# A fused attention and memory-layer kernel: exponentials placed after the copies between turning and weighing, and four VectorE steps reordered

## What was changed

In every slot ScalarE's exponentials of the next unit come after the steps between turning and weighing, not ahead of them. For VectorE, the features (`rot`) of a tile come after a band and half of the second selection, and its normalization (`ln`) after a one-hot; `wo`, the product whose copy the sums of `store` read, is put one slot earlier. Before the features VectorE has one more drain.

```diff
--- before.py
+++ after.py
@@ -107,14 +107,14 @@
     units = [("rel", r + 2, h) for h in range(H1)] + [("pk", r - 1, h) for h in range(H2)]
     slots = [
         ([("band", r - 1, 5), ("top", r + 1, 0), ("top", r + 1, 1), ("lows", r, 0), ("hot", r, 0, 0)], [("mixT", r - 1, 4)]),
-        ([("top", r + 1, 2), ("top", r + 1, 3), ("hot", r, 0, 1)], [("build", r, 0, 0), ("mix", r - 1, 5)]),
+        ([("top", r + 1, 2), ("top", r + 1, 3), ("hot", r, 0, 1)], [("build", r, 0, 0), ("wo", r - 2), ("mix", r - 1, 5)]),
         ([("band", r, 0), ("next", r + 1, 0), ("next", r + 1, 1), ("next", r + 1, 2), ("hot", r, 0, 2)],
-         [("mixT", r - 1, 5), ("build", r, 0, 1), ("wo", r - 2)]),
+         [("mixT", r - 1, 5), ("build", r, 0, 1)]),
         ([("next", r + 1, 3), ("cand", r + 1), ("store", r - 2), ("hot", r, 0, 3)],
          [("turnv", r - 1), ("q", r + 3), ("build", r, 0, 2), ("mix", r, 0)]),
-        ([("rot", r + 3), ("band", r, 1), ("second", r + 1, 0)], [("build", r, 0, 3), ("mixT", r, 0)]),
+        ([("band", r, 1), ("second", r + 1, 0), ("rot", r + 3)], [("build", r, 0, 3), ("mixT", r, 0)]),
         ([("second", r + 1, 1), ("soft", r + 1), ("lows", r, 1), ("hot", r, 1, 0)], [("wout", r + 2), ("apply", r, 0), ("mix", r, 1)]),
-        ([("band", r, 2), ("ln", r + 2), ("hot", r, 1, 1)], [("mixT", r, 1), ("build", r, 1, 0)]),
+        ([("band", r, 2), ("hot", r, 1, 1), ("ln", r + 2)], [("mixT", r, 1), ("build", r, 1, 0)]),
         ([("pick", r + 1, 0), ("hot", r, 1, 2)], [("xT", r + 2), ("build", r, 1, 1), ("mix", r, 2)]),
         ([("band", r, 3), ("pick", r + 1, 1), ("hot", r, 1, 3)], [("pkq", r + 2), ("mixT", r, 2), ("build", r, 1, 2)]),
         ([("sim", r + 2), ("pick", r + 1, 2)], [("build", r, 1, 3), ("mix", r, 3)]),
@@ -141,9 +141,9 @@
             if begun:
                 order.append(("fill", units[n + 1]))
             order.append(("turn", u))
-            if begun:
-                order.append(("exp", units[n + 1]))
         order += between
+        if u and begun:
+            order.append(("exp", units[n + 1]))
         if u:
             order.append(("pv", u))
     return order
@@ -1057,6 +1057,7 @@
                     dve.wait_ge(scores_ready, at("s", plan.s[("rot", t)][-1][0] + 1))
                     dve.wait_ge(rot_in[t % 2], b * (NT // 2) * 16 + 16 * (t // 2) + 16)
                     stand(dve)
+                    dve.drain()
                     for kind in range(2):
                         ins = dve.tensor_tensor(
                             rot_prod[:, kind * 2 * H1 * P:(kind + 1) * 2 * H1 * P].rearrange("p (v h i) -> p v h i", v=2, h=H1),
```

## The program it belongs to

```python
h = concat([tok(x, W), txt], axis=1)            # (4, 1536, 64); patches, rfft, projection
h = h + attn(layernorm(h), ...)                  # 4 heads of 16, relative positions, full softmax
h = h + ffn(layernorm(h), ...)
# attn: content_score = (q + u) k^T; pos_score = rel_shift((q + v) p^T)
#       ctx = softmax((content_score + pos_score) / 8) v; out = ctx @ Wout + bout
# ffn:  product-key memory makes keys and values of every token, 8 heads of 64:
#       sim over 2 x 64 keys per head, top 16 of each; top 16 of the 16 x 16 sums; softmax
#       k, v = weighted sums of 16 gathered rows of keys_table, values_table
#       causal softmax attention over these k, v; out @ Wo
```

## Baseline

| | before |
|---|---|
| median of 3 runs | 6694.37 us (6689.61 to 6697.68) |
| profiled execution: time, span | 6688.44 us, 6686.4 us |
| mean granted clock of TensorE | 0.861 |
| TensorE busy | 5209.3 us (78%) |
| VectorE busy | 4559.3 us (68%) |
| ScalarE busy | 2781.5 us (42%) |
| GpSimd busy | 4412.8 us (66%) |
| chain that ended last | PE 33%, POOL 24%, DVE 15%, issue 14%, ACT 7%, DVEq 5% |

### Its profile

One profiled execution on the slowest core, in us unless ns is written; L12 is line 12 of the kernel. 1 busy time (PEld: TensorE's weight loads), 2 busy tenths in 40 slices (PEclk: granted clock), 3 DMA queues, 4 the chain that ended last, 5 costly groups with the idle time before them and its releaser, 6 DMA issues.

```text
span 6686.4 us, 150729 instructions
## 1 busy us (share of the span) xinstructions
PE 5209.3 (78%) x47144; PEld 4055.7 (61%) x47144; DVE 4559.3 (68%) x16861; ACT 2781.5 (42%) x8051; POOL 4412.8 (66%) x4629
## 2 busy tenths in 40 slices
PE   5557777888887777888788777888888787788877
PEld 1235666666665666666666556666666666666656
DVE  1367777777766777777677677777776677777752
ACT  0023344444444434444444343444444444444434
POOL 0007777776666677777666677777766677777774
PEclk8667888988998878888899888888988877898988
DMA  5213323323232333332222323332322232332331
GB/s 105 51 25 86 99 80 92 94 79 89 78 89 72 86 89 86 93 89 81 80 84 73 87 79 92 93 85 85 95 74 73 83 93 79 92 93 82 88 91 49
DMA packets 298019, 554.00 MB, mean 83 GB/s; under 512 B 115573, under 2 KB 119669, under 8 KB 296693
## 3 DMA queue, kind: packets, MB, share of 16 engines
q0 software_dynamic: 149024, 308.58, 17.6%
q1 hardware_dynamic: 148214, 235.64, 11.6%
HBM read 535.73 MB, written 8.13 MB: 81 GB/s over the span
## 4 chain that ended last, share of the span: by engine, by line
PE 33%; POOL 24%; DVE 15%; issue 14%; ACT 7%; DVEq 5%; DMA 1%; SPq 0%; ACTq 0%; POOLq 0%
POOL union L508 24%; PE ps L761 6%; PE ps L656 5%; PE ps L628 4%; ACT union L856 4%; PE ps L611 3%; PE ps L780 2%; DVE rowpart L1094 2%; PE ps L640 2%; DVEq L1097 2%; PE ps L535 2%; PE ps L801 1%; PE ps L746 1%; PE ps L624 1%; DVE scratch_v L1169 1%
## 5 line engine op out<-in xcount | busy, mean ns | idle before, releaser
L508 POOL DMA_INDIRECT union<-in_kv,index x4608 | 4399.1, 955 | 1887.4 <-issue 1616.9
L864 ACT ACTIVATE union<-ps 128x512 f32<-128x512 f32 (+3 forms) x1344 | 676.7, 551 | 1460.3 <-PE ps L640 1453.4
L856 ACT ACTIVATE union<-ps,rowmax 128x512 f32<-128x512 f32 (+3 forms) x1344 | 850.2, 645 | 663.8 <-DVE rowmax L1098 455.3
L1094 DVE TENSOR_REDUCE rowpart<-ps 128x1 f32<-128x512 f32 (+3 forms) x1216 | 729.3, 643 | 232.5 <-PE ps L628 194.8
L656 PE MATMUL ps<-union,v 128*64 128x128 f32 (+1 forms) x9600 | 649.6, 320 | 244.8 <-ACT spread L894 187.6
L640 PEld LDWEIGHTS ps<-ident,union 128*128 128x128 f32 x4800 | 590.1, 147 | 284.7 <-issue 278.8
L746 PE MATMUL ps<-union 64*128 64x128 f32 x6144 | 504.1, 308 | 315.5 <-ACT union L864 129.0
L761 PE MATMUL ps<-spread,union 128*128 128x128 f32 x6144 | 720.8, 279 | 0.7 <-DMA union<-in_kvd 0.5
L761 PEld LDWEIGHTS ps<-spread,union 128*128 128x128 f32 x6144 | 709.2, 195 | 3.6 <-issue 2.1
L656 PEld LDWEIGHTS ps<-union,v 128*64 128x64 f32 (+1 forms) x9600 | 463.2, 134 | 370.5 <-ACT spread L894 216.7
L746 PEld LDWEIGHTS ps<-union 64*128 64x128 f32 x6144 | 434.1, 210 | 394.7 <-issue 394.6
(11 more groups left out here) (182 smaller groups left out, 7381.2 us busy)
## 6 DMA issues: line engine op xcount, KB each, us to landing
union<-in_kvd SPq DMA_DIRECT2D x768, 256.0 KB
union<-in_kv,index POOLq DMA_INDIRECT x4608
union<-in_x SPq DMA_DIRECT2D x4, 2048.0 KB, 13.2
union<-in_x SPq DMA_DIRECT2D x4, 1920.0 KB, 21.9
rot<-in_c_rot SPq DMA_DIRECT2D x48, 128.0 KB
xt<-xT_scratch SPq DMA_DIRECT2D x48, 32.2 KB
h_scratch<-kT POOLq DMA_DIRECT2D x4, 384.0 KB, 12.7
xT_scratch<-kT POOLq DMA_DIRECT2D x4, 384.0 KB, 3.5
```

The lines of the kernel that those rows point to most:

```text
L508: pool.indirect_dma_start(rows[n % RING][:, s, :], None, a["kv"], bass.IndirectOffsetOnAxis(index[t % 2][:, at:at + 1], 0),).then_inc(gath ...
L856: act.activation(probs[i][:, g * BANK:g * BANK + w], S_ps[:, bank * BANK:bank * BANK + w], ACT.Exp, bias=rowmax[:, i:i + 1], accum_out=tot ...
L864: act.activation(probsT[:, g * BANK:g * BANK + w], bank[:, 0:w], ACT.Copy).then_inc(turned_kept, 1)
L1094: ins = dve.tensor_reduce(rowmax[:, i:i + 1] if len(blocks) == 1 else rowpart[:, i, n:n + 1], S_ps[:, c:c + columns_of(u, g)], AX.X, ALU.m ...
```

## Timing with the edit

Run time went down by 2.9%.

| | after |
|---|---|
| median of 4 runs | 6497.10 us (6494.78 to 6501.44) |
| before, 4 runs | 6691.99 us (6674.77 to 6697.68) |
| ratio | 0.9712, 95% interval 0.9696 to 0.9729 |
| profiled execution: time, span | 6501.44 us, 6499.8 us |
| mean granted clock of TensorE | 0.877 (0.861 before) |

What follows compares the result with a forecast made beforehand. GpSimd's gathers (4608, about 5,885 us) were taken as the bound, leaving some 330 us to win. Savings of 100 + 156 + 100 = 356 us exceeded that, so two thirds, 230 us, were expected: 6694 to about 6460 us, range 6350 to 6590.

Steps and rivals of the forecast that it cites:

- The mechanism: In the attention loop, build and mix copies stop queueing behind exponentials awaiting the row maximum; weighing overlaps exponentials, ring buffers return earlier.
- The ceiling: GpSimd's gathers: it waits only 267.2 us for ring buffers in the 5,000 us stretch, some 330 us scaled to all gathers.
- The share taken of it: About two thirds of the 330 us that GpSimd's buffer waits leave to win, 230 us, was expected as gain.
- The term for the order: ScalarE's exponentials behind the copies: most of weighing's 163.3 us wait for the spread copy goes, about 100 us in the stretch.
- The term for VectorE: Features moved into the rotation wait save 156 us (4 us a tile, 39 tiles); output product a slot earlier, perhaps 100 us.
- the sum: 100 + 156 + 100 = 356 us saved in the 5,000 us stretch, more than the 267.2 us GpSimd leaves.
- The rival: Late mix copies hold back exponentials in every second slot: 576 us exposed at fills, near 6,800 us; chance of slower 0.07.
- The three terms: In the stretch: ScalarE's copies ahead of exponentials about 100 us, VectorE's features 156 us, earlier output product perhaps 100 us.
- the cap: Gathering becomes the bound: GpSimd's buffer waits leave 267.2 us in the stretch, some 330 us over all gathers.

## Review

### Why the prediction was right, and which terms were mis-sized

**The outcome and its cause.** 6460 us was forecast, in a range of 6350 to 6590; 6497 us was measured, 2.9% faster. On this kernel's attention path each head's unit goes from engine to engine: TensorE fills the scores, VectorE takes their maximum, ScalarE the exponentials, TensorE turns the result, ScalarE copies it and TensorE weighs the values with it. The main cause of the gain is the move of ScalarE's exponentials behind the copies between turning and weighing. Alone it took the kernel from 6688.6 to 6501.0 us; the reordered VectorE steps alone took it only to 6635.3 us.

**The mechanism was as forecast.** TensorE no longer waits for a copy that stands behind exponentials, which themselves wait for VectorE's maximum. In the 5,000 us from 1000 to 6000 us weighing's wait for the copy of the spread table fell from 163.3 to 17.3 us. GpSimd gets its buffers back sooner because the attention loop reaches each mix (the product that reads a buffer of gathered rows) sooner, not because the return now stands ahead of the exponentials in ScalarE's order: with the buffers given back only behind the exponentials the changed kernel took 6494.6 us, the same as without. The prediction had named both as gains.

**The ceiling was right in kind, and 60 us too high.** The prediction took from the trace that 4608 gathers need 0.955 + 0.32 us each, 5,885 us, and that GpSimd stood only 267 us in the stretch waiting for a buffer, some 330 us over all gathers. Over the whole span that wait was 269.3 us before, since the start and the end hold almost none; it fell to 69.0 us, by 200 us, and the span fell by 187. Scaling the stretch to all gathers made the ceiling about 60 us too high. The share taken of it, 230 of 330 us, was a guess; it was near the 200 of 269 us that came about, so the ceiling's excess by itself explains the 35 us by which the forecast gain (230 us) passed the measured one (195 us). That the gathers are the limit afterwards was tested: with 12 of 16 rows gathered the changed kernel took 6087 us, 410 us less, and GpSimd's share of the chain that ended last went from 47% to 0%; the kernel before took 6558 us, 130 us less. So the gathers were a partial limit already before. The Trainium skill says in "DMA: Bandwidth & Descriptors", section "SWDGE vs HWDGE vs iDMA", that for a transfer issued from GpSimd a program on that engine computes the descriptors; the trace agrees in so far as each gather keeps GpSimd busy for 0.954 us.

**The term for the order was far too small.** The prediction gave it about 100 us in the 5,000 us (some 120 us over all 48 tiles, an estimate by 48/39), from the one wait for the spread copy. With a quarter of the gathers left out, where nothing caps it, it was worth 434 us (6558 to 6124 us). Two things were missed. First, that row is one of several of the same kind. The waits of the kernel before, 1000 to 6000 us:

```profile
PE ps L780 <- DMA union<-in_kv,index: 129.1, 43, 8.5
...
PE ps L600 <- ACT union L856: 90.6, 41, 11.3
...
PE ps L746 <- ACT v L923: 73.5, 33, 3.6
PE ps L746 <- ACT union L872: 72.2, 39, 3.1
...
PE ps L801 <- ACT vT L920: 53.6, 35, 2.3
...
PE ps L656 <- ACT vT L920: 35.9, 34, 1.8
```

TensorE also waited for the copies of the values (73.5 us), of other products (72.2 us) and of the keys and values that a mix makes (53.6 and 35.9 us), and all of these copies stood behind the same exponentials. In the changed kernel the first two waits are 15.3 and 21.1 us, and the last two are gone. Second, TensorE's clock: with a quarter of the gathers left out its mean granted clock rose, by the order alone, from 0.869 to 0.902. Each stretch of the trace has one of two levels, 0.5 or 1.0 (1.2 and 2.4 GHz), so these means say that TensorE spent 26% and then 20% of the span at the lower one. Its busy time fell from 5197.1 to 4963.9 us for the same 47,144 matmuls. That is 233 us of the 432 us by which the two spans differ; idle time gives the other 199. Which of the two drives the other the runs do not separate. The Trainium skill says in "TensorE: Matmul & The Clock Gate", section "What's actually happening", that the throttled state is the default and activity releases it; the trace agrees in so far as the clock was higher in the kernel where TensorE stood idle less (1157 us against 1356).

**The term for VectorE was far too large.** The prediction gave 156 us to the features (a VectorE step that waits for a rotation product of TensorE) moved behind half of the second top-k selection, and 100 us to the output product a slot earlier. Alone the VectorE steps gave 53 us, and on top of the new order, with a quarter of the gathers left out, 37 us. Two steps of the sum failed. The wait for the output copy, 148.4 us, goes with either part of the change: the order alone brought it to 58.6 us with the product in its old slot, the VectorE steps alone to 53.3 us, both together to 54.9 us. So the earlier product removes next to nothing that the order had left.

And the selection was never fully on the path. The prediction priced it at 4.7 us a tile and the saving at 4 us, but in the kernel before TensorE fills the next scores while VectorE selects. With the features behind the selection VectorE waits for those scores with nothing left to do. From the end of the rotation product to the end of the next row maximum took 8.9 us on average in the kernel before and 7.1 us after (by the timelines of some 40 tiles in the stretch), so 1.8 us a tile were saved there. The waits say the same. With the VectorE steps alone VectorE's waits for the rotation and the output copy fell by 212 us in the stretch, and those for scores rose by 200 us. On top of the new order, with a quarter of the gathers left out, the wait for the rotation fell from 152.6 to 6.7 us while the largest of those for scores rose from 96.9 to 201.6 us, a net 41 us. With all gathers even that is hidden: on top of the new order the VectorE steps were worth 4 us. What the normalization's move and the added drain do each was not measured apart.

**The rival did not come true.** The strongest way to a slower kernel, near 6,800 us, was that exponentials held back by a late mix would stand in the way of every second fill and cost up to 576 us. Such waits did appear: in the stretch the mix waited for gathered rows 91 times, 277.7 us, the wait of the fill for exponentials, in the units of relative attention, rose from 90.6 to 154.0 us, and the fill of the causal attention's units and the similarity products began to wait for them, 65.8 and 68.8 us. That is some 200 us in the stretch and far from the rival's price. One reason may be that a mix that waits for rows waits for GpSimd, whose pace set the time by then; this was not tested by itself. With a quarter of the gathers left out the mix hardly waited for rows (7.4 us), the fill and the similarity products still waited for exponentials (184.5 and 101.0 us), and the order won 434 us.

**The sum was right by its cap.** The three terms added to 356 us in the 5,000 us, some 440 us over all 48 tiles (an estimate, 48/39); with a quarter of the gathers left out the change was worth 471 us. That these two are near is luck: the VectorE part was too high and the order too low by much the same. Both lay above what the gathers leave, and the forecast held because it took the cap and not the sum.

### What to carry to other kernels

On an engine that works in order, place first the short operations that others wait for, and behind them the long one that waits for somebody else; here a move of two lines gave 188 us, all but a few of the 195. Before adding up waits of different engines, ask whether one ordering causes several of them, and where a step is moved into a wait, what the engine will wait for next. And look for the engine just under the limit: its remaining waits cap the gain, and 471 us of better scheduling became 195.

### What was not expected of the hardware

A faster schedule also made TensorE's own work shorter: the same 47,144 matmuls were busy for 5209.3 us at a mean granted clock of 0.861 before, 5069.7 us at 0.877 after, and 4916.3 us at 0.909 after with a quarter of the gathers left out. By the two levels of the granted clock, 0.5 and 1.0, these means put 28%, 25% and 18% of the span at the lower one. So 140 us less busy time went with a gain of 187 us in the span, and TensorE's idle time fell by only 47 us.
